# Float32 scores for the first two units of a cross-attention kernel, with the head, the weight splits and the tail in another order

## What was changed

The scores of units 0 and 1 are computed in float32 from unsplit queries and keys, kept in memory that out_sb and xbo use later; queries of units 2 and 3 are projected in float32 too. x and the first columns of Wk and Wq load in smaller pieces over two queues. Matmuls on a tile of ones stand ahead of and behind the transposes of x. The first two slots are written out: the second holds unit 3's queries, value pieces 2, 3 and (1, 0), and unit 4's keys. What was unit 1's second value piece goes to slot 2. The lower half of Wq is split in GpSimd's slot 6, w1 on VectorE in slots 9 and 10. In the tail epsilon is added on VectorE, and TensorE's output projections are interleaved with tail_values, without the four idle matmuls.

```diff
...
+        first_kT = out_sb[:, :, :].rearrange("p (u t) d -> p u (t d)", u=2)
+        first_qT = xbo[:, 0:4, :].rearrange("p (u t) d -> p u (t d)", u=2)
+        xT0 = xbo[:, 4:6, :].rearrange("p t d -> p (t d)")
...
+        first, second = slice(0, 2 * P), slice(2 * P, HALF)
...
         def pieces_before(u):
-            return 4 + min(u, UNITS - 4) if u > 1 else 2 + 2 * u
+            return 4 + min(u, UNITS - 4) if u > 2 else 5
...
         def has_piece(u):
-            return 0 < u < UNITS - 4
+            return 1 < u < UNITS - 4
...
-            return ptr_lo if u == 2 else score_bank[0]
+            return score_bank[0]
...
-            sp.dma_start(x_sb[:, 0:TT, :], xt[:, 0:TT, :]).then_inc(ld_x0, 16)
-            sp.dma_start(wk_sb[:, lower], Wk[:, lower]).then_inc(ld_wk[0], 16)
-            sp.dma_start(wq_sb[:, lower], Wq[:, lower]).then_inc(ld_wq[0], 16)
+            sp.dma_start(x_sb[:, 0, :], xt[:, 0, :]).then_inc(ld_x0[0], 16)
+            sp.dma_start(wk_sb[:, first], Wk[:, first]).then_inc(ld_wk_first, 16)
+            sp.dma_start(wk_sb[:, second], Wk[:, second]).then_inc(ld_wk[0], 16)
             sp.dma_start(wv_sb[:, lower], Wv[:, lower]).then_inc(ld_wv[0], 16)
+            sp.dma_start(wq_sb[:, second], Wq[:, second]).then_inc(ld_wq[0], 16)
...
+            def power(ve, rs, t, s_eps, s_rstd, n):
+                pool.wait_ge(s_eps, n)
+                nc.gpsimd.tensor_tensor(rs[:, t:t + 1], ve[:, t:t + 1], neghalf[:, t:t + 1], ALU.pow).then_inc(s_rstd, 1)
...
             pool.wait_ge(xn_made, TT)
             low_half(ctx_lo[:, 0:NK], ctx_sb[:, 0:NK], ctx_hi[0:C, 0:NK], ctx_hi_made, ctx_lo_made)
+            low_half(wv_lo[:, lower], wv_sb[:, lower], wv_hi[0:C, lower], wv_hi_made, wv_lo_made)
             low_half(wk_lo[:, lower], wk_sb[:, lower], wk_hi[0:C, lower], wk_hi_made, wk_lo_made)
-            low_half(wv_lo[:, lower], wv_sb[:, lower], wv_hi[0:C, lower], wv_hi_made, wv_lo_made)
-            low_half(wq_lo[:, lower], wq_sb[:, lower], wq_hi[:, lower], wq_hi_made, wq_lo_made)
+            pool.wait_ge(ld_wk[1], 16)
+            nc.gpsimd.tensor_copy(wk_hi[0:C, upper], wk_sb[:, upper]).then_inc(wk_rest_hi, 1)
             pool.wait_ge(ld_wv[1], 16)
             nc.gpsimd.tensor_copy(wv_hi[0:C, upper], wv_sb[:, upper]).then_inc(wv_rest_hi, 1)
+            norm(0, 0)
             norm(0, 2)
-            pool.wait_ge(first_normed, 3)
             low_half(wk_lo[:, upper], wk_sb[:, upper], wk_hi[0:C, upper], wk_rest_hi, wk_rest)
...
                 if u == 1:
+                    low_half(wv_lo[:, upper], wv_sb[:, upper], wv_hi[0:C, upper], wv_rest_hi, wv_rest)
                     shift_wk()
-                    low_half(wv_lo[:, upper], wv_sb[:, upper], wv_hi[0:C, upper], wv_rest_hi, wv_rest)
...
                 if u == 6:
+                    pool.wait_ge(ld_wq_first, 16)
+                    pool.wait_ge(ld_wq[0], 16)
+                    split(wq_hi[:, lower], wq_lo[:, lower], wq_sb[:, lower], wq_made, 2)
+                if u == 7:
                     normalise_x(2)
-                if u == 7:
+                if u == 8:
                     x_and_bias()
...
-                rstd2(LAST, t)
+                power(ve2, rs2, t, ln2_eps, ln2_rstd, LAST * TT + t + 1)
...
-                rstd(ve3, rs3, mv3, slice(t, t + 1), ln3_aggr, LAST * TT + t + 1, ln3_eps, ln3_rstd, LAST + t + 1)
+                power(ve3, rs3, t, ln3_eps, ln3_rstd, LAST + t + 1)
...
+            act.dma_start(x_sb[:, 1, :], x[P:2 * P, :]).then_inc(ld_x0[1], 16)
             act.dma_start(ctx_sb[:, 0:NK], ctxT[:, 0:NK]).then_inc(ld_ctx0, 16)
+            act.dma_start(wq_sb[:, first], Wq[:, first]).then_inc(ld_wq_first, 16)
...
+            def keep_first_k(u):
+                act.wait_ge(k_done, u + 1)
+                nc.scalar.activation(first_kT[:, u, :], proj_bank[:, :], ACT.Copy).then_inc(k_kept, 1)
...
-            high_half(ctx_hi[0:C, 0:NK], ctx_sb[:, 0:NK], ld_ctx0, ctx_hi_made)
-            high_half(wk_hi[0:C, lower], wk_sb[:, lower], ld_wk[0], wk_hi_made)
-            keep_k_hi(0)
-            high_half(wv_hi[0:C, lower], wv_sb[:, lower], ld_wv[0], wv_hi_made)
             keep_xT()
-            keep_xT_hi(0)
-            keep_q_hi(0, ptr_hi)
-            keep_k_hi(1, ptr_lo)
-            keep_q_hi(1, pv_bank)
-            high_half(wq_hi[:, lower], wq_sb[:, lower], ld_wq[0], wq_hi_made)
-            high_half(wk_hi[0:C, upper], wk_sb[:, upper], ld_wk[1], wk_rest_hi)
+            high_half(ctx_hi[0:C, 0:NK], ctx_sb[:, 0:NK], (ld_ctx0,), ctx_hi_made)
+            keep_first_k(0)
+            high_half(wv_hi[0:C, lower], wv_sb[:, lower], (ld_wv[0],), wv_hi_made)
+            high_half(wk_hi[0:C, lower], wk_sb[:, lower], (ld_wk_first, ld_wk[0]), wk_hi_made)
             exp_tile(0, 0)
             exp_tile(0, 1)
+            keep_first_k(1)
             exp_tile(0, 2)
-            keep_values(0, 0, 0, ptr_lo)
+            exp_tile(0, 3)
+            keep_transposed(0, 0)
+            keep_values(0, 0, 0)
+            exp_tile(1, 0)
+            exp_tile(1, 1)
+            keep_k_hi(2)
+            keep_q_hi(2, q_bank(2))
+            keep_transposed(0, 1)
+            exp_tile(1, 2)
             keep_values(1, 0, 1)
-            exp_tile(0, 3)
-            for u in range(UNITS):
+            exp_tile(1, 3)
+            keep_transposed(1, 0)
+            keep_k_hi(3)
+            exp_tile(2, 0)
+            keep_values(2, 0, 2)
+            exp_tile(2, 1)
+            keep_transposed(1, 1)
+            keep_q_hi(3, q_bank(3))
+            exp_tile(2, 2)
+            keep_values(3, 0, 3)
+            keep_xT_hi(0)
+            exp_tile(2, 3)
+            keep_values(4, 1, 0, ptr_hi)
+            keep_attn(0)
+            for u in range(2, UNITS):
...
+            def add_eps(ve, mv, t, aggr, s_aggr, s_eps):
+                dve.wait_ge(s_aggr, aggr)
+                nc.vector.tensor_scalar(ve[:, t:t + 1], mv[:, t, 1:2], EPS, None, ALU.add).then_inc(s_eps, 1)
...
+            def keep_first_q(u, src):
+                dve.wait_ge(q_done, u + 1)
+                nc.vector.tensor_scalar(first_qT[:, u, :], src[:, 0:NQ], SCALE, None, ALU.mult).then_inc(q_kept, 1)
...
             row_max(0, 0)
             row_max(0, 1)
-            keep_q_lo(1, pv_bank)
             row_max(0, 2)
-            first_norm(0)
+            row_rden(0, 0)
+            row_max(0, 3)
+            row_rden(0, 1)
             first_norm(1)
             row_rden(0, 2)
-            row_max(0, 3)
-            for u in range(UNITS):
+            keep_transposed(0, 0)
+            row_max(1, 0)
+            row_max(1, 1)
+            row_rden(0, 3)
+            row_rden(1, 0)
+            first_norm(3)
+            row_max(1, 2)
+            row_rden(1, 1)
+            keep_transposed(0, 1)
+            keep_k_lo(2)
+            keep_q_lo(2, q_bank(2))
+            row_rden(1, 2)
+            row_max(1, 3)
+            row_rden(1, 3)
+            for u in range(1, UNITS):
...
+                if u == 1:
+                    keep_xT_lo(0)
...
-                if u == 6:
-                    dve.wait_ge(ld_ffn, 3 * 16)
-                    nc.vector.tensor_copy(w1_hi[:, :], w1_sb[:, :]).then_inc(w1_hi_made, 1)
-                if u == 7:
-                    dve.wait_ge(w1_hi_made, 1)
-                    low_half(w1_lo[:, :], w1_sb[:, :], w1_hi[:, :], w1_lo_made)
...
+                if u == 9:
+                    dve.wait_ge(ld_ffn, 3 * 16)
+                    nc.vector.tensor_copy(w1_hi[:, :], w1_sb[:, :]).then_inc(w1_hi_made, 1)
+                if u == 10:
+                    dve.wait_ge(w1_hi_made, 1)
+                    low_half(w1_lo[:, :], w1_sb[:, :], w1_hi[:, :], w1_lo_made)
...
-            residual(LAST, 0, tail_wo_bank[0])
-            norm2(LAST, 0)
-            residual(LAST, 1, tail_wo_bank[1])
-            norm2(LAST, 1)
+            for t in range(TT):
+                residual(LAST, t, tail_wo_bank[t])
+                add_eps(ve2, mv2, t, LAST * TT + t + 1, ln2_aggr, ln2_eps)
+                norm2(LAST, t)
...
+                add_eps(ve3, mv3, t, LAST * TT + t + 1, ln3_aggr, ln3_eps)
...
-            def scores(u):
-                s, s3 = u % 2, u % 3
-                pe.wait_ge(q_lo_made, u + 1)
-                pe.wait_ge(k_lo_made, u + 1)
+            def first_scores(u):
+                pe.wait_ge(q_kept, u + 1)
+                pe.wait_ge(k_kept, u + 1)
                 for qt in range(2):
                     if u > 0:
-                        pe.wait_ge(exped, 4 * (u - 1) + 2 * qt + 2)
+                        pe.wait_ge(exped, 2 * qt + 2)
+                    for h in range(2):
+                        r = cols(h, DH)
+                        nc.tensor.matmul(score_bank[2 * qt + h][:, :], first_qT[r, u, cols(qt, P)], first_kT[r, u, :],
+                                         start=True, stop=True).then_inc(scored, 1)
+            def scores(u):
+                s, s3 = u % 2, u % 3
```

(209 more changed lines are left out.)

14 lines of the change are left out of this document (3 added, 11 removed).

## The program it belongs to

```python
# B = 4, Nq = 256, Nk = 512
xn = layernorm(x)
q, k, v = xn @ Wq, context @ Wk, context @ Wv       # 16 heads x 64
attn = softmax(einsum('bhid,bhjd->bhij', q, k) * SCALE, axis=-1)
x = x + einsum('bhij,bhjd->bhid', attn, v) @ Wo + bo
t = layernorm(x)
y = t + relu(t @ w1[0] + b1[0]) @ w2[0] + b2[0]
return x + (y - mean(y)) * rsqrt(var(y) + 1e-5) * gamma + beta
```

## Baseline

| what | value |
|---|---|
| time, median of 3 (lowest to highest) | 248.72 us (247.94 to 248.95) |
| profiled execution: time, span | 248.26 us, 246.4 us |
| TensorE (PE) busy | 237.6 us, 96% |
| VectorE, ScalarE, GpSimd (DVE, ACT, POOL) busy | 189.1, 193.0, 183.2 us |
| load of two x tiles, issue to landing | 4.59 us, landed at 5.33 us |
| one key projection or value piece, three matmuls, from the first's start to the next group's | 0.68 to 0.81 us |
| one output projection group of the tail, x4 matmuls | 0.24 us |
| last unit's two tail_values, each x16 matmuls | 0.87 us |

### One profiled run, no edit

The page is one execution under the profiler, slowest core; times in us unless marked ns, Lnnn a source line. Parts: engine busy times, 40 slices in busy tenths (PEclk is TensorE's granted clock), DMA queues, the critical chain, the costliest instruction groups (busy, mean ns, idle before and its releaser), DMA issues.

```text
span 246.4 us, 6558 instructions
## 1 busy us (share of the span) xinstructions
PE 237.6 (96%) x2522; PEld 177.5 (72%) x2522; DVE 189.1 (77%) x476; ACT 193.0 (78%) x481; POOL 183.2 (74%) x226
## 2 busy tenths in 40 slices
PE   7889999999999999999999999999999999999993
PEld 3365777777667787778777877777877777878872
DVE  1598788888898769778888679787788678866545
ACT  3699988888988669998799668999699668996521
POOL 1858999999979677988589675955588764955963
PEclk9999999999999999999999999999999999999999
DMA  6960100040000010000001000000000000000000
GB/s 172 282 185 3 24 3 0 3 100 0 0 3 3 12 25 0 3 0 3 0 3 39 17 3 3 3 0 3 3 0 4 21 3 1 4 0 3 3 21 21
DMA packets 6142, 5.98 MB, mean 24 GB/s; under 512 B 640, under 2 KB 4736, under 8 KB 6112
## 3 DMA queue, kind: packets, MB, share of 16 engines
q1 hardware_dynamic: 5440, 4.26, 6.4%
q0 software_dynamic: 560, 1.11, 2.1%
q10 hardware_dynamic: 112, 0.20, 0.4%
HBM read 3.93 MB, written 0.52 MB: 18 GB/s over the span
## 4 chain that ended last, share of the span: by engine, by line
PE 84%; DVE 6%; POOL 5%; DMA 2%; ACT 2%; issue 1%; POOLq 0%; DVEq 0%
PE pv_bank L868 22%; PE score_bank L838 16%; PE ptr_lo L855 12%; PE score_bank L876 4%; PE score_bank L772 4%; POOL probs L307 3%; PE proj_bank L821 2%; DVE negmax L610 2%; PE pv_bank L814 2%; PE proj_bank L810 2%; PE proj_bank L809 2%; PE pv_bank L815 2%; DMA x_sb<-in_x 2%; PE score_bank L773 2%; PE score_bank L774 2%; PE ptr_hi L855 2%
## 5 line engine op out<-in xcount | busy, mean ns | idle before, releaser
L307 POOL TENSOR_TENSOR probs<-probs,rden 128x512 f32<-128x512 f32 x125 | 128.2, 1045 | 44.4 <-DVE rden L615 40.7
L462 ACT ACTIVATE probs<-score_bank,negmax 128x512 f32<-128x512 f32 x128 | 87.9, 687 | 9.8 <-DVE negmax L610 5.3
L610 DVE TENSOR_REDUCE negmax<-score_bank 128x1 f32<-128x512 f32 x128 | 84.4, 680 | 5.6 <-PE score_bank L838 5.4
L868 PE MATMUL pv_bank<-probsT,values 128*64 128x256 f32 x496 | 60.3, 385 | 0.0
L468 ACT ACTIVATE probsT<-ptr_lo 128x512 f32<-128x512 f32 x63 | 37.4, 593 | 23.1 <-PE ptr_lo L855 22.5
L625 DVE COPY probsT<-ptr_hi 128x512 f32<-128x512 f32 x63 | 42.9, 681 | 14.5 <-PE ptr_hi L855 14.5
L855 PEld LDWEIGHTS ptr_lo<-ident,probs 64*128 64x128 f32 x504 | 38.1, 139 | 17.3 <-issue 13.1
L855 PE MATMUL ptr_lo<-ident,probs 64*128 64x64 f32 x504 | 42.8, 225 | 1.4 <-ACT values L458 0.6
L868 PEld LDWEIGHTS pv_bank<-probsT,values 128*64 128x64 f32 x496 | 32.8, 136 | 15.5
L855 PE MATMUL ptr_hi<-ident,probs 64*128 64x64 f32 x504 | 43.0, 225 | 0.0
L855 PEld LDWEIGHTS ptr_hi<-ident,probs 64*128 64x128 f32 x504 | 38.1, 139 | 0.5
(11 more groups left out here) (194 smaller groups left out, 390.1 us busy)
## 6 DMA issues: line engine op xcount, KB each, us to landing
ctx_sb<-in_ctxT SPq DMA_DIRECT2D x1, 576.0 KB, 7.6
wq_sb<-in_Wq SPq DMA_DIRECT2D x2, 256.0 KB, 5.0
wo_sb<-in_Wo SPq DMA_DIRECT2D x1, 512.0 KB, 8.0
w_sb<-in_w SPq DMA_DIRECT2D x2, 256.0 KB, 7.3
wk_sb<-in_Wk SPq DMA_DIRECT2D x2, 192.0 KB, 5.0
wv_sb<-in_Wv SPq DMA_DIRECT2D x2, 192.0 KB, 5.3
x_sb<-in_x SPq DMA_DIRECT2D x1, 384.0 KB, 6.2
ctx_hi<-ctx_hi POOLq DMA_DIRECT2D x3, 128.0 KB, 2.4
```

The lines of the kernel that those rows point to most:

```text
L307: nc.gpsimd.tensor_tensor(probs[:, u % 2, i, :], probs[:, u % 2, i, :], rden[:, u % 2, i:i + 1].to_broadcast([P, NK]), ALU.mult).then_inc( ...
L462: nc.scalar.activation(probs[:, u % 2, i, :], score_bank[i][:, :], ACT.Exp, bias=negmax[:, u % 2, i:i + 1], accum_out=den[:, u % 2, i:i + ...
L610: nc.vector.tensor_reduce(negmax[:, u % 2, i:i + 1], score_bank[i][:, :], AX_X, ALU.max, negate=True).then_inc(maxed, 1)
L868: ins = nc.tensor.matmul(pv_bank[cols(h, DH), 0:NQ], values[:, kt, c:c + DH], probsT[:, u % 2, h, kt, :], start=(kt == 0), stop=(kt == KT ...
```

## A guess before measuring

TensorE was taken to set the time from the fourth unit on, leaving only head and tail: +0.6 us and -0.6 us, taken as -0.2 us since x may land sooner still. Forecast 248.5 us, range 247.2 to 249.7.

## Measured

The kernel now needs 0.72% more time.

The changed kernel took 250.19 us (median of six runs, 249.96 to 251.23) beside 248.64 us before: ratio 1.0072, 95% interval 1.0057 to 1.0087. It is slower by 1.55 us. The profiled execution took 250.22 us with a span of 248.4 us, 2.0 us longer than the span before. That is more than the 1.55 us between the medians, since the profiled execution before, 248.26 us, lies 0.4 us under its median.

The account below looks back on a forecast made before the run.

Parts of the forecast that it names:

- The splits in later slots cost nothing: From the fourth unit on: TensorE busy 187.75 of 188 us, VectorE and GpSimd have room, so moved splits cost nothing.
- The first scores only 0.2 us sooner: Head: x about 0.3 us sooner, but idle matmuls and first_k(0) precede first_q; first scores about 0.2 us before 10.55 us.
- x might land sooner still: Head: x landing earlier than the assumed 0.3 us gain, the reason given for taking -0.2 us in total.
- GpSimd's longer queue holds the first product and the transposes back: Head: three low halves (1.27 us each) and two casts precede norm(0, 0); first transposes of probs about 15.4, not 15.11 us.
- 0.6 us lost at the third unit's transposes: End of the head: following the waits through the second unit, the third unit's transposes begin about 0.6 us later.
- The put-off value piece: Head: one value piece of 0.7 us still undone at the first transposes of probs; no separate term in the sum.
- 0.6 us won in the tail: Tail: tile 0's last projection 0.4 us sooner, eps on VectorE about 0.1 us less, twice; sum -0.6 us.

## Afterwards

### Why the prediction was wrong

The prediction was no real difference, 248.5 us in a range of 247.2 to 249.7 us; the kernel took 250.19 us, 1.55 us more than before.

**Main cause.** The new head makes TensorE do more and wait as long, and from there on TensorE has no gap in which the delay could be made up. From the start of its useful work (5.97 us before, 5.88 us after) to the third unit's first transposes it needs 24.78 us instead of 23.17 us, and has by then done one value piece of 0.69 us less. Its idle time there is 2.59 us, where it was 2.44 us. Two causes are shown by runs. With GpSimd's two casts moved behind the first two products of probabilities the kernel took 249.49 us, 0.7 us less. With the matmuls on ones behind the transposes of x left out as well it took 249.18 us. With these matmuls alone left out it took 250.95 us, no less: in the profiled execution TensorE's granted clock fell to half for over 3 us. The last 0.6 us against the kernel before was not isolated by a run. The trace points to dearer work: the scores of the first two units keep TensorE busy 3.95 us instead of 3.45 us, and the put-off value piece is paid for later.

**The splits in later slots cost nothing: right.** TensorE is busy 188.00 of the 188 us between 37 and 225 us. The 0.24 us that it had stood idle behind GpSimd's addition of the bias to x (2.37 us, at 62.8 us) went away.

**The first scores only 0.2 us sooner: wrong in size.** They came 1.2 us sooner (9.33 instead of 10.55 us), since x in two loads of 64 KB was there at 3.0 us instead of 5.33 us, not 0.3 us sooner. With x in one load the new head began its scores at 10.83 us, so the earlier x is the whole gain. In the old order the same two loads made the kernel slower (ratio 1.0026), because the context behind them then landed so late that TensorE's first key projection, ahead of all else in its queue, started 0.7 us later. The forecast had also taken off 0.2 us because x might land sooner still; x did, and that came to nothing at the end.

**GpSimd's longer queue holds the first product and the transposes back: a right wait, at 15.4 us too late, and without the collision.** The first transposes of probs came at 14.64 us, 0.47 us sooner than before instead of 0.3 us later, because of the early start; of the 1.22 us won, 0.75 us was lost on the way. VectorE's product of one tile takes 0.49 us alone. It started at 13.14 us, as GpSimd finished a cast and was about to begin its own product (13.16 to 14.21 us), and ended at 14.49 us. With the casts moved it took 0.71 us, and in another run that met GpSimd's work 1.69 us. The Trainium skill, SBUF — State Buffer, section "Who interferes with whom", says that a VectorE tensor_scalar in a 2-port mode and a GpSimd instruction contend for a shared pair of ports, and that whoever issues first gets it while the other "fully blocks". The traces agree on the blocking: all seven stretched products, in six kernels, ended 0.27 to 0.28 us after GpSimd's own product had ended, whatever their start. In the changed kernel VectorE's product was 0.02 us ahead of GpSimd's and still came second; it had begun while GpSimd's cast ran.

**0.6 us lost at the third unit's transposes: the term that failed.** It was 1.52 us (29.14 to 30.66 us). The prediction itself had the first transposes 0.3 us later, with one key projection and one value piece of 0.7 us each still undone, and the second unit's scores 0.3 us longer; it gave no working for how these became 0.6 us. There was too little idle time left to take them in: behind the first transposes TensorE had stood idle for only 0.59 us before. That stretch, from the first to the third unit's transposes, grew from 14.03 to 16.02 us: 1.64 us more busy and 0.35 us more idle (0.94 us). In it are the key projection (0.80 us), the second unit's scores in float32 (1.96 instead of 1.80 us) and the queries of the third and fourth units in float32 (0.67 and 0.70 instead of 0.62 us each); the other 0.55 us of busy time is not broken down. The stretch stayed at 16.09 us with the casts and the matmuls on ones undone, so neither of these is in it.

**The put-off value piece: left out of the sum.** From the third to the last unit's first transposes the kernel needs 202.10 us instead of 201.66 us, 0.44 us more: the piece of 0.69 us, less the 0.24 us of idle time that went away. This fits the two numbers, and was not tested by a run.

**0.6 us won in the tail: wrong in size.** The first tile's residual began 0.26 us sooner against the start of the tail, where 0.4 us was expected, and the time from the end of the variance to the start of GpSimd's power is 0.25 us instead of 0.34 us, as expected. But the second tile ends the kernel; its projection waits for the same TensorE work as before, and it began its residual only 0.1 us sooner. From the last unit's transposes to VectorE's last result it takes 13.44 us instead of 13.60 us: 0.16 us won.

**Left open.** A version with float32 scores undone and nothing else was not run. With the casts and the matmuls on ones both undone, the trace shows where the last 0.6 us lies: the third unit's transposes come 0.44 us later than in the kernel before (29.58 us), 0.31 us more is lost up to the last unit's, and the tail gives back 0.16 us. How the first part splits between dearer passes and the remaining waits is not shown by a time. The changed kernel's own run of 251.23 us had an average granted clock of 0.988, where its other five had 0.995 to 1.000; that the clock fell in its head is likely but was not traced.

### What to carry to other kernels

Where one engine is busy without a gap from some point on, write a ledger for the head: when its useful work starts, how long it is busy and idle until that point, and which pieces of work are not yet done. An earlier start that is not seen in that sum is no gain. Before moving an elementwise product between VectorE and GpSimd, look at what the other engine runs in the same microsecond: the slack of one queue and the collision of both decide more than the length of the instruction. A smaller and earlier load helps only if what stands next in the queue is not a load that it delays.

### What was not expected of the hardware

- Two loads of 64 KB on two queues landed 2.0 and 2.2 us after their issue, where one load of 128 KB had taken 4.6 us.
- VectorE's 128x512 float32 product by a column: 0.49 us alone, 0.71, 1.35, 1.53 and 1.69 us when it met GpSimd's instructions. In the cases over 1 us it waited for two of them in a row, the one that ran when it began and the one behind that.
- TensorE's granted clock fell to half after it had stood idle for 1.75 us between 12.2 and 13.9 us, and the second unit's scores took 3.66 us; with the 1.56 us wait of the changed kernel, and with 0.93 us, the profiled clock stayed at full speed. In the kernel with x in one load it fell after a wait of 1.57 us, with one of 1.85 us ahead of it.
